# Query rows issued by GpSimd, mask loads behind them, sums judged earlier, and the last rows stored in a block of their own

**Profiler page.** How to read it: one execution, slowest core, us unless ns; L and a number is a source line. 1 busy time by engine, 2 the same in 40 slices (tenths; PEclk the granted TensorE clock), 3 DMA queues, 4 the chain that set the end, 5 groups by cost and what they waited for, 6 DMA issues and landing times.

```text
span 457.2 us, 9653 instructions
## 1 busy us (share of the span) xinstructions
PE 399.9 (87%) x3756; PEld 230.1 (50%) x3756; DVE 361.1 (79%) x593; ACT 315.7 (69%) x405; POOL 76.1 (17%) x148
## 2 busy tenths in 40 slices
PE   8759987688878979998998979999989799988893
PEld 6535322234333545554664546555635465466783
DVE  4838798989787787987988889988899789946232
ACT  3326777578656788677986898688967986865250
POOL 7112035290000010830000204700001000001000
PEclk9975988699888998999999999999989999999899
DMA  6773399604435000036342000143300000000000
GB/s 134 216 185 73 66 291 259 124 9 121 91 78 139 1 2 0 2 55 149 65 95 90 1 1 1 27 86 71 65 18 1 1 1 0 4 0 13 0 1 16
DMA packets 26717, 29.21 MB, mean 64 GB/s; under 512 B 4190, under 2 KB 20948, under 8 KB 26668
## 3 DMA queue, kind: packets, MB, share of 16 engines
q1 hardware_dynamic: 23460, 25.00, 23.0%
q0 software_dynamic: 1280, 2.63, 2.9%
q10 hardware_dynamic: 1928, 0.92, 0.8%
HBM read 16.61 MB, written 1.84 MB: 40 GB/s over the span
## 4 chain that ended last, share of the span: by engine, by line
PE 66%; DVE 13%; issue 6%; ACT 4%; DMA 3%; SPq 3%; POOL 3%; ACTq 1%; DVEq 0%; POOLq 0%
PE pv L789 17%; PE ffn L820 14%; PE ffn L810 12%; PE score L738 11%; DVE tiles L1240 7%; PE misc L655 2%; PE misc L671 2%; SPq L433 2%; DMA q_two<-hid 2%; PE misc L662 2%; PE misc L649 1%; POOL kpart L563 1%; POOL kT L556 1%; ACT tiles L938 1%; DMA qstack<-q_three 1%
## 5 line engine op out<-in xcount | busy, mean ns | idle before, releaser
L1240 DVE TENSOR_TENSOR tiles<-score,maskT 128x1024 f32<-128x1024 f32 (+1 forms) x208 | 249.1, 1218 | 32.7 <-PE score L738 29.6
L938 ACT ACTIVATE tiles<-tiles 128x1024 f32<-128x1024 f32 (+1 forms) x208 | 209.4, 1051 | 22.2 <-DVE tiles L1240 21.0
L789 PE MATMUL pv<-tiles,vals 128*9 128x256 f32 (+1 forms) x1664 | 116.3, 400 | 0.9 <-DVE osum L1300 0.8
L738 PE MATMUL score<-qstack,kstack 51*128 51x256 bf16 (+1 forms) x832 | 86.4, 290 | 12.8 <-DVE tiles L1240 9.9
L820 PE MATMUL ffn<-w,hid 128*128 128x128 f32 x512 | 68.1, 286 | 10.1 <-ACT hid L958 6.2
L820 PEld LDWEIGHTS ffn<-w,hid 128*128 128x128 f32 x512 | 62.4, 197 | 15.8 <-issue 12.5
L738 PEld LDWEIGHTS score<-qstack,kstack 51*128 51x128 bf16 (+1 forms) x832 | 25.2, 97 | 84.9 <-issue 54.8
L810 PE MATMUL ffn<-xn2T,w 128*128 128x256 f32 x256 | 65.4, 391 | 0.1
L789 PEld LDWEIGHTS pv<-tiles,vals 128*9 128x9 f32 (+1 forms) x1664 | 36.3, 92 | 49.0 <-issue 24.2
L810 PEld LDWEIGHTS ffn<-xn2T,w 128*128 128x128 f32 x256 | 45.0, 191 | 11.0 <-issue 3.9
L947 ACT ACTIVATE hid<-ffn,bias_cols 128x256 f32<-128x256 f32 x64 | 26.8, 470 | 34.0 <-PE ffn L810 32.7
(11 more groups left out here) (182 smaller groups left out, 281.0 us busy)
## 6 DMA issues: line engine op xcount, KB each, us to landing
mask_nat<-in_mask_Bx1xSxS_ff_dram SPq DMA_DIRECT2D x24, 256.0 KB, 4.3
kstack<-kpart SPq DMA_DIRECT2D x64, 75.0 KB
kstack<-kpart SPq DMA_DIRECT2D x64, 50.0 KB
ctx_nat<-in_ctx_dram SPq DMA_DIRECT2D x12, 256.0 KB, 4.1
w<-in_L_ffn_W_dram SPq DMA_DIRECT2D x1, 2048.0 KB, 11.0
kstack<-kpart SPq DMA_DIRECT2D x60, 25.0 KB
q_three<-hid POOLq DMA_DIRECT2D x3, 192.0 KB, 4.7
qstack<-q_three POOLq DMA_DIRECT2D x2, 288.0 KB, 8.9
```

Of the source, the lines that this page charges most:

```text
L738: last = nc.tensor.matmul(to[0:k, a * BANK + j * S:a * BANK + (j + 1) * S], kstack[rt, pair, ch * P:ch * P + k], qstack[rt, b, pair], star ...
L789: last = nc.tensor.matmul(pv[32 * j:32 * j + HD + 1, 0:S], vals[0:k, ch, 4 * hg + j, :], tiles[0:k, g % NB, at:at + S], start=(ch == 0), s ...
L938: nc.scalar.activation(tiles[0:k, g % NB, :], tiles[0:k, g % NB, :], ACT.Exp).then_inc(exp_done, 1)
L1240: return nc.vector.tensor_tensor(tiles[0:k, buffer, :].rearrange("p (h s) -> p h s", h=4), scores[0:k, :].rearrange("p (h s) -> p h s", h= ...
```

**Old kernel.**

| | before |
|---|---|
| median of 3 runs | 455.92 us |
| lowest, highest | 452.5, 456.38 us |
| profiled execution: its own time, its span | 459.57 us, 457.2 us |
| PE busy | 399.9 us (87%) |
| DVE busy | 361.1 us (79%) |
| ACT busy | 315.7 us (69%) |
| POOL busy | 76.1 us (17%) |
| granted TensorE clock, mean of the span | 0.938 |
| chain that ended last | PE 66%, DVE 13%, issue 6%, ACT 4%, DMA 3% |

**Task.**

```python
qh, kh, vh = split(ln(x) @ Wq + bq), split(ctx @ Wk + bk), split(ctx @ Wv + bv)
scores = einsum("bhqd,bhkd->bhqk", qh, kh) / sqrt(128) + mask * -1e9
x = x + merge(softmax(scores) @ vh) @ Wo + bo
xn = ln(x)
gate = l2norm(xn @ Wp) @ l2norm(sim).T / temperature
comb = top-2 of gate, softmax over the two, zero elsewhere     # [b, s, 8]
h = gelu(xn @ W1[e] + b1[e])                                    # every expert e
out = x + sum over e of comb[..., e] * (h @ W2[e] + b2[e])
```

**Patch.** The stores of the first batch's query parts, and the loads that bring them back as rows, are issued by GpSimd (`send_first`) instead of ScalarE, ahead of the last key parts. SyncE loads one mask piece ahead of the other rows of x and two behind them; pieces 3 to 6 wait until the query rows are in place, and the next batch's context goes behind the second key stack. The three bias loads move from SyncE to ScalarE's queue. TensorE's filler behind the third mask piece is 8 products instead of 12, and 3, 3 and 6 stand between the waits of the first `stacked`. The transposes of mask pieces 3 to 6 and the first mixed feed-forward units move by one or two slots. `judge` runs ahead of the last b2 step, and the verdict's step ahead of the last half of the down units. The last batch's output is stored in a block of its own, behind the branch on the verdict.

```diff
--- before.py
+++ after.py
@@ -44,11 +44,11 @@
 BOUND_SLOT = 32
 NORM_SLOT = 15
 COMBINE_SLOT = 25
-MIXED_SLOTS = [27, 27, 29, 31, 31, 33, 33, 35, 35, 37, 39, 39, 41, 43, 45, 47]
+MIXED_SLOTS = [29, 29, 31, 31, 33, 33, 35, 35, 37, 37, 39, 39, 41, 43, 45, 47]
 DOWN_SLOTS = [57, 57, 59, 59, 61, 61, 63, 63]
 BUFFERS = 9
 WARM = 8
-FILL = {("kT", 3): 2, ("maskT", 0): 2, ("maskT", 1): 6, ("shift", 0): 4, ("maskT", 2): 12}
+FILL = {("kT", 3): 2, ("maskT", 0): 2, ("maskT", 1): 6, ("shift", 0): 4, ("maskT", 2): 8}
 AHEAD = 6
 EXP_LAG = 2
 
@@ -89,7 +89,7 @@
 
 
 
-    first_batch = [(0, "maskT", 0, 3), (1, "maskT", 0, 4), (2, "maskT", 0, 5), (4, "maskT", 0, 6),
+    first_batch = [(2, "maskT", 0, 3), (3, "maskT", 0, 4), (4, "maskT", 0, 5), (6, "maskT", 0, 6),
                    (5, "xnT0", 0, 1), (9, "xnT0", 0, 2), (11, "q", 0, 1), (13, "q", 0, 2),
                    (29, "simT", 0, 0), (31, "WpT", 0, 0), (33, "WpSim", 0, 0)]
     during = [(0, "maskT", 0, 5), (2, "maskT", 0, 6), (3, "v", 0, 1), (6, "v", 0, 2), (8, "v", 0, 3), (9, "oT", -1, 3),
@@ -439,23 +439,22 @@
                     for i in range(PARTS):
                         sp.dma_start(qstack[i:i + RT + 1:RT, b], shift_part[i][:, :]).then_inc(shift_in, 16)
 
-                sp.dma_start(bias_rows[EF:EF + 1, :], rows(bq, 1)).then_inc(bias_in, 16)
-                sp.dma_start(bias_rows[EF + 1:EF + 2, :], rows(bk, 1)).then_inc(bias_in, 16)
-                sp.dma_start(bias_rows[0:EF, :], b1.rearrange("e (c p) -> (e c) p", p=P)).then_inc(bias_in, 16)
                 load_ctx(0)
 
                 for i in range(NK4):
                     sp.wait_ge(ctx_in[i], 16)
-                load_mask(0, 0, 2)
+                load_mask(0, 0, 1)
                 sp.dma_start(xs[:, TT:NT, :], x[1:B].rearrange("b (t p) d -> p (b t) d", p=P)).then_inc(x_in, 16)
                 for dst, src in ((wv[:, :], Wv), (bv_all[:, :], rows(bv, P))):
                     sp.dma_start(dst, src).then_inc(w_in, 16)
-                load_mask(0, 2, MB)
+                load_mask(0, 1, 3)
                 stack_keys(0, 0)
                 place_shift(0)
-                load_mask(0, MB, NM2)
+
+                sp.wait_ge(qs_in[0], 16 * QDMAS)
+                load_mask(0, 3, NM2)
+                stack_keys(0, 1)
                 load_ctx(1)
-                stack_keys(0, 1)
                 stack_keys(0, 2)
                 stack_keys(0, 3)
                 for b in range(B):
@@ -479,8 +478,7 @@
                         sp.dma_start(out[b - 1].rearrange("(t p) d -> p t d", p=P),
                                      xs[:, (b - 1) * TT:b * TT, :]).then_inc(out_done, 16)
                 sp.wait_ge(result_ready, B)
-                sp.dma_start(out[B - 1].rearrange("(t p) d -> p t d", p=P), xs[:, (B - 1) * TT:, :]).then_inc(out_done, 16)
-                sp.wait_ge(out_done, 16 * B)
+                sp.wait_ge(out_done, 16 * (B - 1))
 
 
             @block.gpsimd
@@ -516,6 +514,16 @@
                 for dst, src in ((bo_all[:, :], rows(bo, P)), (b2_rows[:, :], b2), (sim_rows[:, :], sim), (wp[:, :], Wp),
                                  (wo[:, :], Wo), (tiny[:, 0:1], bass.AP(temp.tensor, temp.offset, [[0, P], [1, 1]]))):
                     pool.dma_start(dst, src).then_inc(wrest_in, 16)
+
+                def send_first():
+
+                    pool.wait_ge(qsplit_done, PARTS)
+                    pool.dma_start(q_three[0], qparts[:, :, 0:S]).then_inc(q_out, 16)
+                    pool.dma_start(q_two[0], qparts[:, 0:PARTS - 1, 0:S]).then_inc(q_out, 16)
+                    pool.wait_ge(q_out, 16 * 2)
+                    for kp in range(PARTS):
+                        for a in range(2):
+                            pool.dma_start(*query_rows(0, 1, kp, a)).then_inc(qs_in[0], 16)
 
                 def stack_last_parts():
 
@@ -578,6 +586,7 @@
                                             ALU.subtract).then_inc(shift_ready, 1)
 
 
+                send_first()
                 stack_last_parts()
                 pool.wait_ge(ve_ready, 2)
                 nc.gpsimd.tensor_tensor(rstd[:, TT:NT], var_eps[:, TT:NT], minus_half[:, TT:NT],
@@ -724,9 +733,15 @@
 
                     pe.wait_ge(ks_in[hg], 16 * (KDMAS * (b + 1) - (HG if hg == 0 else 0)))
                     if hg == 0:
+                        if b == 0 and not exact:
+                            keep_busy(3)
                         pe.wait_ge(k2_in, 16 * HG)
                         pe.wait_ge(ones_in, 16 * 2)
+                        if b == 0 and not exact:
+                            keep_busy(3)
                         pe.wait_ge(qs_in[min(b, 1)], 16 * QDMAS)
+                        if b == 0 and not exact:
+                            keep_busy(6)
                         pe.wait_ge(shift_in, 16 * PARTS * (b + 1))
 
                 def products(b, hg, ch, to):
@@ -866,9 +881,9 @@
                         for unit in first_half:
                             ffn_unit(B - 1, unit)
                 for unit in mixed[2:] + last_half:
+                    if unit == last_half[0]:
+                        misc_step(len(steps) - 1, *steps[-1])
                     ffn_unit(B - 1, unit)
-
-                misc_step(len(steps) - 1, *steps[-1])
 
 
             @block.scalar
@@ -960,21 +975,13 @@
 
                 act.dma_start(xs[:, 0:TT, :], x[0].rearrange("(t p) d -> p t d", p=P)).then_inc(x0_in, 16)
                 act.dma_start(wq[:, :], Wq).then_inc(q_in, 16)
+                act.dma_start(bias_rows[EF:EF + 1, :], rows(bq, 1)).then_inc(bias_in, 16)
+                act.dma_start(bias_rows[EF + 1:EF + 2, :], rows(bk, 1)).then_inc(bias_in, 16)
+                act.dma_start(bias_rows[0:EF, :], b1.rearrange("e (c p) -> (e c) p", p=P)).then_inc(bias_in, 16)
                 act.wait_ge(ident_ready, 1)
                 nc.scalar.activation(junk[:, 0:1], ident[:, 0:1], ACT.Copy)
                 for n, (kind, b, i) in enumerate(before):
                     misc_step(n, kind, b, i)
-                    if kind == "kT" and i == NK4 - 2:
-
-                        act.wait_ge(qsplit_done, PARTS)
-                        act.dma_start(q_three[0], qparts[:, :, 0:S]).then_inc(q_out, 16)
-                        act.dma_start(q_two[0], qparts[:, 0:PARTS - 1, 0:S]).then_inc(q_out, 16)
-                    if kind == "maskT" and i == 1:
-
-                        act.wait_ge(q_out, 16 * 2)
-                        for kp in range(PARTS):
-                            for a in range(2):
-                                act.dma_start(*query_rows(0, 1, kp, a)).then_inc(qs_in[0], 16)
                 for b in range(B):
                     for slot in range(SLOTS):
 
@@ -1413,6 +1420,8 @@
                 for n in range(first_after, len(steps) - 1):
                     if steps[n][0] == "xnT":
                         normalise(B - 1)
+                    if steps[n][0] == "b2":
+                        judge()
                     if steps[n][0] == "combT":
 
                         between = [lambda: choose(B - 1, 0), lambda: choose(B - 1, 1), lambda: combine(B - 1)]
@@ -1424,10 +1433,9 @@
                     for unit in late_at.get(steps[n][0], []):
                         take_unit(B - 2, unit)
                 for unit in mixed + last_half:
+                    if unit == last_half[0]:
+                        misc_step(len(steps) - 1, *steps[-1])
                     take_unit(B - 1, unit)
-
-                judge()
-                misc_step(len(steps) - 1, *steps[-1])
 
         with ExitStack() as own:
             attempt(own, False)
@@ -1436,6 +1444,15 @@
         with nc.If(redo != 0):
             with ExitStack() as own:
                 attempt(own, True)
+
+        with ExitStack() as own:
+            last_out = own.enter_context(nc.semaphore("last_out"))
+            block = own.enter_context(nc.Block())
+
+            @block.sync
+            def _(sp):
+                sp.dma_start(out[B - 1].rearrange("(t p) d -> p t d", p=P), xs[:, (B - 1) * TT:, :]).then_inc(last_out, 16)
+                sp.wait_ge(last_out, 16)
 
 
 _INS = ["x", "ctx_1024", "mask_Bx1xSxS2_ff0", "L0_xattn_Wq", "L0_xattn_bq", "L0_xattn_Wk", "L0_xattn_bk",
```

**Outcome.** Run time went down by 0.72%.

| | before | after |
|---|---|---|
| median of 20 runs | 455.32 us | 452.16 us |
| lowest, highest | 451.81, 462.21 us | 448.79, 459.18 us |
| ratio after to before, 95% interval | | 0.9928 [0.9902, 0.9955] |
| profiled execution: its own time, its span | 459.57, 457.2 us | 451.4, 449.7 us |
| first score product starts | 30.26 us | 31.72 us |

The kernel is faster by 0.72%, 3.2 us by the medians. The profiled pair lies 7.5 us apart, more than the medians, since the executions of one kernel scatter by some 10 us; so sizes are taken from the timed ratios, and the traces tell where. Ratios use only the runs in the faster of two states that executions fall into, and no reading rests on the profile of the start alone, the one that fell in the slower.

The account below looks back on a forecast made before the run. The prediction took TensorE to bound most of the kernel (66% of the span), but not its start. It summed 3 us from the start, 1 from the clock and 0.7 lost at the end to 3.3 us: 452.6 us, range 447.5 to 456.5.

Parts of the forecast that it names:

- an earlier first score: Start of the kernel: first score product near 27.3 us instead of 30.26, a gain of 3 us.
- a higher clock: 36 to 46 us: fillers shorten TensorE's idle stretch, half clock missed in part; VectorE caps gain near 2, counted 1 us.
- 0.7 us lost at the end: Kernel's end: about 2.2 us removed, 2.5 to 3 added by the store, some 0.3 delay of the last b2 sum.
- the query rows: Start: GpSimd issues their stores at about 11.2 us, some 3 us sooner; rows in place near 25 to 26 us.
- the shift rows: Start: the wait ending last; SyncE's issue ends at 24.97 us, about 2 us to land, scores near 27.3.
- judging's 2.2 us: Kernel's end: judging the sums, 450.38 to 452.57 us, would be hidden by the change, about 2.2 us removed.
- what the store adds behind the branch: Kernel's end: the output's store, its issue and another block's barrier behind the branch add 2.5 to 3 us.

Follow-up runs that it names:

- the start alone: Kernel before with only the change's query rows by GpSimd, new load order, fillers and later mask transposes; 460.06 us, ratio 1.0080 [1.0012, 1.0147].

**Why the prediction was right in its number and wrong in its reason.**

It forecast 452.6 us; 452.16 was measured. The sum behind it was 3 us from an earlier first score, 1 us from a higher clock, 0.7 us lost at the end. The first did not come, the second is not settled, the third had the right sign and was too small, and the main cause was not among them. That the number came out was luck.

**The main cause: the first down units moved from slot 27 to slot 29.** These are the products of the expert layer's second half, which need the Gelu. Before, TensorE stood still for 2.7 us in each of batches 1, 2 and 3 until ScalarE had loaded the Gelu table and made the first Gelu (in batch 1: the product at 170.44 us, idle since 167.78). In slot 29 the Gelu is done when TensorE comes to it. With this one line changed alone the kernel took 452.43 us (ratio 0.994, interval 0.9877 to 1.0002), and the whole change with this line taken back took 457.72 us, ratio 1.0048 [0.9997, 1.0100] against 0.9928 [0.9902, 0.9955] with it: 5.5 us. The profiled pair gives 7.0: 8.4 us less in three groups of slots, 2.9 us given back in the groups behind, and 1.5 us less behind the last group, where the clock no longer fell. The prediction did not speak of these slots at all. The profile page had the row that would have told: the down units' line, with 10.1 us idle before it, 6.2 of them behind ScalarE's Gelu.

**The step that failed: "scores start near 27.3. That is 3 us."** They started at 31.72 us, 1.46 later than before. One link held: the query rows were forecast in place by 25 to 26 us, and the last of them landed at 26.2, though their stores went out only 1.2 us sooner and not 3. The next link failed: the shift rows were taken to be issued by 24.97 us as before, "behind the key rows, which the change leaves there", and to land some 2 us later. The key rows did stay, but the shift rows were issued from 26.5 to 28.2 us and landed at 29.4. The product that makes them stands in TensorE's order behind the transposes of the second mask piece. The change puts that piece behind 384 KB of x and two loads of 64 KB, so that it was issued at 14.14 us instead of 8.15, and TensorE waited 3.8 us for it, where before it waited 2.4 us for the first piece and none for this. The shift's product came at 23.43 us instead of 19.11:

```profile
19.11 0.61 PE L675 MATMUL score<-ub,negblk 128*16 128x256 f32 x2
```

From the landing at 29.4 us to the first score TensorE still worked on filler, 2.3 us more. With the mask piece put back ahead of x the wait fell to 1.3 us, and yet the first score came at 32.15: the last key parts, which GpSimd now issues behind the query rows, landed at 28.3 us, and 3.9 us of filler stood behind them. So three terms of the path were missed: loads that are only reordered still delay what waits for them, an engine that takes over the issue of the query rows issues its own key parts later, and filler between the waits stands on the path as soon as the waits are over. The start of the change alone took 460.06 us, ratio 1.008 [1.0012, 1.0147]. Its size inside the whole change is less certain: with the end's loss beside it, the whole change with the old slots came to only 1.0048.

**The clock, counted as 1 us: not settled.** From 31 to 46 us the granted clock was 0.89 instead of 0.52. From the first score to the first finished group took 34.2 us instead of 35.0, 0.8 less. But with the same start and only the last store put back it took 37.0 us, at a granted clock of 0.71, and with the old start in two other kernels 34.5 and 34.8. The clock also fell earlier with the new start, to 0.50 between 18.5 and 25 us, behind the wait for the mask.

**The end, counted as 0.7 us lost: the right side, too small.** From the last result to the end of the span it took 8.8 us instead of 6.8, so 2.0 were lost. The prediction took judging's 2.2 us as removed, which is right only because the store left the same place: with the sums judged early and the store left inside the block the tail was 6.5 us, so that judging alone was worth 0.3. The term that was too small is what the store adds behind the branch, counted as 2.5 to 3 us. Before, 4.6 us followed the end of judging; after, 8.8 followed the last result, 4.2 more. The store started 5.3 us behind the last result and took 3.1 us to land, instead of 1.8.

So the sum came out near the measured time because a gain that was not seen, some 5.5 us, paid for 3 us of expected gain that did not come, about 1.3 us of loss at the end more than was counted, and the first score's delay, 1.5 us in the profiled pair: 3.3 + 5.5 - 3 - 1.3 - 1.5 = 3.0, where 3.2 was measured. That this closes so well is partly chance too: timed alone, the parts have intervals of half a per cent and more. They fix the cause and the sign of the slots, not each size to a microsecond.

**What to carry to other kernels.**

Where an engine works in order, read the idle column of every line on it, also of lines that the change's few words do not name, and ask what each moved slot number does to the wait in front of it: 2.7 us three times in the middle were worth more than both ends. Before a term is counted as removed, look at what runs beside it and ends at the same time; judging beside a store that stayed in place was worth 0.3 us, not 2.2. Reordered loads and filler are not free: each stands in some engine's order ahead of something, and that something has to be followed to the first product that counts.

**What the runs showed of the hardware.**

The same pause of TensorE does not always cost the clock. From 130 to 135 us TensorE was busy for 3.02 of 5 us both before and after, at a granted clock of 0.91 and 1.00; the next 5 us were granted 0.50 before and 1.00 after (stretch, us, the engines' busy time, then the granted clock). Before:

```profile
135.00:140.00 5.00, 4.53 (x32) 1.71 (x30) 2.44 (x2) 3.53 (x5) 0.00 (x0) 0.50 0.43 85
```

After:

```profile
135.00:140.00 5.00, 3.52 (x37) 1.87 (x36) 4.19 (x6) 3.73 (x6) 0.00 (x0) 1.00 0.45 91
```

The group of slots around it took 23.66 us before and 21.06 after, though no part of the change acts there: 2.6 of the 7.5 us by which the profiled pair differs. Why one fell and the other did not, no run shows. The Trainium skill, in "TensorE: Matmul & The Clock Gate", section "What's actually happening", says that the clock has only two levels and that activity lifts it; the trace agrees on the levels, with 0.50 and 1.00 in every stretch that is not mixed, and shows here that equal busy time need not lead to the same one.

Elsewhere the clock went with the change. In the last batch a pause of 1 us was followed by products at 0.50 in each of three executions with the expert units in their old slots, and at 1.00 in each of four with the new ones.

Switching ScalarE's table cost 1.28 us in front of the Gelus, and no more: the last exponential ended at 167.98, the load started at 167.99 and the first Gelu at 169.28. The Trainium skill, in "ScalarE: Activation LUTs", section "What ACT_TABLE_LOAD costs", gives about 1283 ns for the load, which the trace shows, and about 1380 ns of drain on top, which it does not.

With the bias loads moved from SyncE's queue to ScalarE's, SyncE begins the context's loads 1.1 us sooner (0.81 us instead of 1.88), and the first rows of x, on ScalarE's queue, land in 3.7 us instead of 2.1. The other executions agree, with 3.5 to 3.7 us in the new order and 2.1 to 2.3 in the old; whether the context's loads or the biases that follow in its own queue slow it was not tried apart. The query parts were complete 1.25 us later (12.35 instead of 11.10), in front of all that the change meant to hasten.
